# Graph convolution and routed feed-forward on one core: column registers loaded for four groups at once, the W1 norm inside feature tile 4, transposes half a tile later

## The chip, the cores and the metric

The kernel runs on 1 core of one Trainium2 chip. The metric is the device time of one execution in microseconds (us), median of the runs; lower is better.

## The reference

```python
def _gcn_conv(x, W, b, src, dst, inv_sqrt_deg, n_nodes):
    h = x @ W
    norm = inv_sqrt_deg[src] * inv_sqrt_deg[dst]
    msg = h[src] * norm[:, None]
    out = jax.ops.segment_sum(msg, dst, num_segments=n_nodes)
    return out + b
...
h = jax.nn.relu(_gcn_conv(x, W1, b1, ...))      # x: layernorm of (1250, 1024); W1: 1024 x 1500
out = _gcn_conv(h, W2, b2, ...)                 # W2: 1500 x 1024
x = x + out
...
base = jnp.einsum('bcd,od->bco', x, W)          # x: layernorm again; W: 1024 x 1024
proj = _l2norm(xf @ Wp.T + bp, axis=1)          # picks one of 4 low-rank experts per row
...
return base + res                               # added to x
```

There are 1250 nodes and 40,000 edges sorted by target, plus a loop at each node. The inputs are float32.

## The kernel before

The program is written engine by engine, with semaphores by hand; each engine runs its list in the order in which it stands. Matrix products use pairs of float16 numbers (high and low part), so a float32 product is three float16 ones, and every operand is split: ACT writes the high part (`split_hi`, line 1137 for weights), DVE the low part (`split_lo`, line 839). A power-of-two scale taken from a norm comes before each split: squares are summed on ACT, a small matmul on PE adds them over the partitions (`norm_mm`, line 1590), ACT takes the root (line 1128), DVE makes the scale.

**Adjacency matrix (about 14 to 159 us).** The edges are cut into 313 chunks of 128. NG = 45 steps handle one group of up to KG = 7 chunks each, from the last group down. In step `st` PE first makes the scores of group `st + 2` (line 1490, 7 matmuls into one of two PSUM pairs), which ACT turns into one-hot rows by a relu (line 1190); DVE makes the key rows (line 748, a ring of four groups). Then come the chunk products of group `st` (line 1528). A product's PSUM column isn't known before the run, so PE's sequencer reads it from SBUF into registers: `pe.load` (line 1518) reads the n columns of the step's group out of `place_row` (8 places a group) and `snap` (line 1519) makes addresses of them. 40 windows of the matrix share four PSUM banks: `open_window` (line 1503) waits until the window four places on has been copied out (`take`, by DVE at lines 733 and 735, by ACT at 1157 and 1158).

**First product, W1 (159 to 277 us).** For each feature tile f of 8, PE adds up ten parts of six matmuls (`t1_part`, line 1451; t from 9 to 0). From f = 2 on, PE waits until the values of tile f - 2 have left PSUM. For each f DVE takes three values out (line 854), ACT makes the high part and its square (1251, 1254), DVE the low part (860). Between the tiles, in the same engine lists, stand the squares of W1 (f = 0 to 2) and, after the norm, its 16 splits, which `W1_AT` deals out over f: 2, 3, 4, 3, 4 for f = 3 to 7. W1 comes through two stage buffers, and a buffer's next load is issued when DVE has made the low part. Before, `norm_mm(1)` stands on PE between f = 3 and f = 4. The next product (line 1652, 12 tiles) needs, for feature tile k of its first tile, 2(k + 1) splits and the low parts of tile k.

**Second aggregation (574 to 679 us).** For each row tile t of 10, `conv2` adds up ten parts of four matmuls (line 1703; 8.6 us a tile). DVE adds the result to x and makes the layernorm's numbers (936 to 954), ACT writes the normalized rows to the one buffer `val` (1365), `turn` transposes them on PE (line 1695, 8 matmuls of 128 x 128 float32 into banks 6 and 7), ACT and DVE split the result (1351, 961). ACT writes the next rows when the turn before has been done. Before, `turn(t - 1)` stands after conv2 of tile t, and `turn(9)` before the third projection (line 1736).

Of the kernel before, what the change touches and what calls it, by code (L numbers as in the profile page):

```python
# [21 lines left out]
ACT = mybir.ActivationFunctionType  # L22
F32 = mybir.dt.float32
F16 = mybir.dt.float16
I32 = mybir.dt.int32
# [14 lines left out]
NT = -(-N // P)  # L40
# [20 lines left out]
KG = 7  # L61
# [3 lines left out]
NG = -(-NCH // KG)  # L65
# [47 lines left out]
    return step_of(LAST_CHUNK[u])  # L113


FSLOT = 16
FBUFS = 3
NF = -(-NCH // FSLOT)
# [32 lines left out]
SIM_LATER = 5  # L151

SQ1_AT = {0: range(SQ_A, SQ_A + 4), 1: range(SQ_A + 4, SQ_A + 8), 2: range(SQ_A + 8, 2 * FT)}
W1_AT = {f: range(*v) for f, v in {3: (0, 2), 4: (2, 5), 5: (5, 9), 6: (9, 12), 7: (12, 16)}.items()}
W2_AT = {7: (0, 1, 2), 8: (3, 4, 5), 9: (6, 7, 8), 10: (9, 10), 11: (11,)}

def build(nc, x, src_rows, dst_rows, ranges, line, member, W1, b1, W2, b2, WT, WpdT, bp, simT, temp, WuT, out):
    with ExitStack() as ctx:
# [29 lines left out]
        c = Carve(arena2, A2)  # L188
# [3 lines left out]
        c = Carve(arena2, A2)  # L192
# [3 lines left out]
        c = Carve(arena2, A2)  # L196
        hT = [c.take(MT * N).rearrange("p (m d) -> p m d", m=MT) for _ in range(2)]
        c = Carve(arena2, A2)
# [23 lines left out]
        keys = c.take(2 * CROWS).rearrange("p (h j e) -> p h j e", h=2, j=CG)  # L222
        slot_key = c.take(NG * KG * 2).rearrange("p (s two) -> p s two", two=2)
        key_iota = c.take(KEYS)
        place_row = c.take(NG * 8, I32)
        key_col = c.take(CROWS, F32)
        src_col = c.take(CROWS, F32)
        c = Carve(arena4, A4)
# [97 lines left out]
        S_ = Sems()  # L326
# [768 lines left out]
        def _(act):  # L1095
# [64 lines left out]
            def take_rest(u, from_bank, number):  # L1160
# [11 lines left out]
            A(feat[:, :, 2, :], low_i, ACT.Copy).then_inc(S_["feat_made_a"], 1)  # L1172

            act.wait_ge(S_["places_turned"], 1)
            A(place_row[0:1, :].rearrange("p (g i) -> p g i", i=8)[:, :, 0:KG],
              bank[5][0:1, 0:NG * KG].rearrange("p (g i) -> p g i", i=KG), ACT.Copy, scale=2.0)\
                .then_inc(S_["places_made"], 1)

            act.wait_ge(S_["flag_set"], 1)
            bad = act.value_load(flag_i[0:1, 0:1], min_val=0, max_val=P)  # L1180
# [227 lines left out]
        def _(pe):  # L1408
# [37 lines left out]
            def t1_part(f, t, js, first, last):  # L1446
                m = rows(t, N)
                for p, xp in enumerate((xs_hi, xs_lo)):
                    for j in js:
                        n0, n = DSPLIT[j]  # L1450
                        ins = T.matmul(bank[3 * (f % 2) + j][:, 0:n], xp[0:m, t, f * P:(f + 1) * P],  # L1451
                                       adj[0:m, t, n0:n0 + n], start=(first and p == 0), stop=(last and p == 1),
                                       skip_group_check=True)
                return ins
# [15 lines left out]
            pe.wait_ge(S_["flag_set"], 1)  # L1470
            bad = pe.value_load(flag_i[0:1, 0:1], min_val=0, max_val=P)
            with pe.If(bad == 0):
                place = [[pe.alloc_register(f"place{h}_{i}") for i in range(KG)] for h in range(2)]

                def scores(st):

# [36 lines left out]
                for st in range(NG):  # L1513
                    g = NG - 1 - st
                    n = min(KG, NCH - KG * g)
                    if st + AHEAD < NG:
                        scores(st + AHEAD)
                    pe.load(place[st % 2][0:n], place_row[0:1, 8 * g:8 * g + n])
                    at = [pe.snap(r, min_val=512 * WBANK, max_val=512 * (WBANK + WBANKS - 1) + NT * (SUP - 1))
                          for r in place[st % 2][0:n]]  # L1520
                    pe.wait_ge(S_["src_made"], st + 1)
                    pe.wait_ge(S_["key_made"], st + 1)
                    for i in range(n - 1, -1, -1):
                        c = KG * g + i
                        for u in range(NSUP - 1, -1, -1):
                            if FIRST_CHUNK[u] == c:
                                open_window(u)
                        ins = T.matmul(psum[:, bass.ds(at[i], SKEYS)], src_hot[:, KG * st % SRING + i, :],  # L1528
                                       key_hot[:, st % (KRING // KG), i, :], start=False, stop=False,
                                       skip_group_check=True)  # L1530
                        if c in MARKS:
                            ins.then_inc(S_["mains_done"], 1)
# [96 lines left out]
            for f in range(2, FT):  # L1629
                pe.wait_ge(S_["t1_val"], 3 * (f - 1))  # L1630
                for t in range(NT - 1, -1, -1):
                    if t == 0:
                        t1_rest(f)
                    ins = t1_part(f, t, (0, 1, 2), t == NT - 1, t == 0)
                ins.then_inc(S_["t1_mm"], 1)
                if f == 3:
                    norm_mm(1, W1_, B1_ + 1)


            for mt in range(MT):  # L1640
# [67 lines left out]
            for t in range(NT):  # L1708
                if t < 3:
                    pe.wait_ge(S_["z_val"], 2 * (NT - 2 + t))  # L1710
                else:
                    pe.wait_ge(S_["x2_done"], t - 2)
                for s in range(NT):
                    if t == 0:
                        pe.wait_ge(S_["z_lo"], 2 * s + 2)
                    if s == NT - 1:
                        with pe.If(big > 0):
                            pe.wait_ge(S_["rest_in"], 16)
                            for s2 in range(NT):
                                conv2(t, s2, rest2, False, False)  # L1720
                    ins = conv2(t, s, adj, s == 0, s == NT - 1)
                ins.then_inc(S_["o_mm"], 1)
                if t >= 1:
                    turn(t - 1)


            def project(t):
# [11 lines left out]

            pe.wait_ge(S_["stage_lo"], 2 * FT + MT + FT)  # L1740
            for t in range(NT):
                if t == 2:
                    turn(NT - 1)
                project(t)


# [104 lines left out]
```

## Time and profile before

| | |
|---|---|
| median of 3 runs | 833.75 us (833.04 to 833.92) |
| the profiled execution | 831.89 us |
| its span, first to last instruction | 830.1 us |
| PE busy (matmul) | 732.7 us, 88% |
| DVE, ACT, POOL busy | 315.8, 307.5, 110.0 us |
| mean granted TensorE clock | 0.984 |

A busy PE is not PE at its peak: matmuls overlap and their ends are modelled. PE's sequencer (PEq, in some views PEldq) loads registers, branches and waits; these instructions are not counted as busy. A wait is put down to the semaphore that came last, so an engine named there need not be the cause. Time on the chip beside the span is 831.89 - 830.1 = 1.8 us.

### The profile page before, as it was taken

Reading aid. Unit: us, or ns where it says so; the run is one execution under the profiler, and the core shown is the slowest. Engines: PE = TensorE matmul, PEld = TensorE weight load, DVE = VectorE, ACT = ScalarE, POOL = GpSimd, SP = SyncE. Lnnn points to the kernel's source line nnn. Section 1 sums busy time; section 2 is a strip of 40 time slices with the busy share of each in tenths; the row PEclk is TensorE's granted clock in tenths of the full one; section 3 lists DMA queues with packets and bytes.
Section 4 is the critical chain, followed back from the end, with each engine's and each line's share of the span. In section 5 each row is a group of like instructions: output and inputs, shape, how many; then the busy total and the mean of one; then the engine's idle time right before and its main releaser. Section 6 shows DMA issues by size and latency. Waiting matters only on the chain.

```text
span 830.1 us, 11007 instructions
## 1 busy us (share of the span) xinstructions
PE 732.7 (88%) x4182; PEld 410.8 (49%) x4182; DVE 315.8 (38%) x705; ACT 307.5 (37%) x605; POOL 110.0 (13%) x152
## 2 busy tenths in 40 slices
PE   3566656699799899999999999999599999989997
PEld 2455545454454455555644444445245567534443
DVE  6455333333345211124411001002866656953222
ACT  5445443336455475656733124311133225300000
POOL 4227735000000000000000000001900010210000
PEclk9999999999899999999999999999899999999999
DMA  5300000205334412204301013102321022011111
GB/s 186 125 4 2 3 3 2 67 18 158 106 96 124 134 55 100 85 10 128 103 31 28 14 52 106 60 1 98 150 66 59 1 76 88 1 51 51 51 51 45
DMA packets 20269, 53.75 MB, mean 65 GB/s; under 512 B 4151, under 2 KB 6967, under 8 KB 20208
## 3 DMA queue, kind: packets, MB, share of 16 engines
q1 hardware_dynamic: 18256, 46.40, 17.5%
q0 software_dynamic: 1952, 6.49, 2.0%
q8 instruction: 44, 0.72, 0.4%
q14 instruction: 17, 0.14, 0.1%
HBM read 47.52 MB, written 5.12 MB: 63 GB/s over the span
## 4 chain that ended last, share of the span: by engine, by line
PE 70%; ACT 10%; DVE 10%; DMA 5%; issue 3%; SPq 2%; ACTq 0%; POOL 0%; DVEq 0%
PE psum L1675 19%; PE psum L1652 17%; PE psum L1765 10%; PE psum L1703 9%; PE psum L1528 5%; ACT arena L1190 4%; PE psum L1451 4%; DMA stage<-in_W 4%; PE psum L1490 3%; DVE arena L839 2%; DVE arena L991 1%; ACT junk L1254 1%; ACT arena L1137 1%; PE psum L1695 1%; ACT arena L1251 1%
## 5 line engine op out<-in xcount | busy, mean ns | idle before, releaser
L1652 PE MATMUL psum<-arena 128*128 128x417 f16 (+3 forms) x864 | 156.2, 342 | 5.3 <-DVE arena L860 4.4
L1675 PE MATMUL psum<-arena 128*128 128x512 f16 (+1 forms) x720 | 155.9, 379 | 0.0
L1652 PEld LDWEIGHTS psum<-arena 128*128 128x128 f16 (+1 forms) x864 | 86.4, 100 | 74.1 <-DVE arena L860 4.9
L1675 PEld LDWEIGHTS psum<-arena 128*128 128x128 f16 (+1 forms) x720 | 72.2, 101 | 82.6
L1765 PE MATMUL psum<-arena 128*128 128x512 f16 (+1 forms) x480 | 106.0, 381 | 0.6 <-DVE arena L1008 0.6
L1528 PE MATMUL psum<-arena 128*128 128x130 f16 x313 | 50.2, 297 | 46.7 <-ACT arena L1190 38.4
L1451 PE MATMUL psum<-adj,arena 128*128 128x417 f16 (+3 forms) x480 | 89.9, 348 | 0.3 <-issue 0.3
L1703 PE MATMUL psum<-arena,adj 128*128 128x512 f16 (+3 forms) x400 | 89.5, 384 | 0.0
L1765 PEld LDWEIGHTS psum<-arena 128*128 128x128 f16 (+1 forms) x480 | 48.3, 101 | 56.8 <-issue 1.6
L1451 PEld LDWEIGHTS psum<-adj,arena 128*128 128x128 f16 (+1 forms) x480 | 47.3, 99 | 40.3 <-issue 4.1
L595 POOL TENSOR_TENSOR arena<-arena,row_bc 128x1024 f32<-128x1024 f32 (+1 forms) x10 | 23.1, 2346 | 303.4 <-DMA arena<-in_x 303.4
L1703 PEld LDWEIGHTS psum<-arena,adj 128*128 128x128 f16 (+3 forms) x400 | 40.6, 101 | 45.8 <-issue 2.2
L1190 ACT ACTIVATE arena<-psum 128x896 f16<-128x896 f32 (+1 forms) x45 | 41.1, 912 | 59.2 <-PE psum L1490 59.1
L1528 PEld LDWEIGHTS psum<-arena 128*128 128x128 f16 x313 | 33.1, 116 | 60.0 <-issue 57.1
L917 DVE TENSOR_TENSOR arena<-val,arena 128x512 f16<-128x512 f32 (+1 forms) x20 | 13.8, 692 | 127.6 <-ACT arena L1332 127.6
L893 DVE TENSOR_TENSOR arena<-val,arena 128x417 f16<-128x417 f32 (+3 forms) x36 | 21.4, 594 | 94.7 <-ACT arena L1292 94.7
L839 DVE SCALAR_TENSOR_TENSOR arena<-stage,small,arena 128x768 f16<-128x768 f32 (+3 forms) x40 | 39.9, 1028 | 41.5 <-ACT arena L1137 41.5
L1071 DVE SCALAR_TENSOR_TENSOR arena<-psum,small,arena 128x512 f32<-128x512 f32 (+1 forms) x40 | 27.6, 745 | 63.6 <-PE psum L1765 46.1
L1329 ACT ACTIVATE val<-psum,small 128x512 f32<-128x512 f32 (+1 forms) x20 | 13.6, 679 | 98.0 <-PE psum L1675 96.3
L748 DVE TENSOR_TENSOR arena<-arena 128x910 f16<-128x910 f16 x45 | 34.3, 765 | 37.9 <-PE psum L1528 37.9
L1137 ACT ACTIVATE arena<-stage,small 128x768 f16<-128x768 f32 (+3 forms) x40 | 35.8, 928 | 27.4 <-DMA stage<-in_W 26.4
L1490 PE MATMUL psum<-line,arena 128*128 128x128 f16 x313 | 41.6, 309 | 3.1 <-DMA arena<-arena 2.3
(247 smaller groups left out, 698.2 us busy)
## 6 DMA issues: line engine op xcount, KB each, us to landing
stage<-in_W SPq DMA_DIRECT2D x32, 384.0 KB, 3.1
stage<-in_W SPq DMA_DIRECT2D x22, 512.0 KB, 3.4
arena<-in_x SPq DMA_DIRECT2D x18, 512.0 KB, 7.2
stage<-in_WT SPq DMA_DIRECT2D x12, 512.0 KB, 3.6
out<-arena POOLq DMA_DIRECT2D x9, 512.0 KB, 2.9
stage<-in_WpdT SPq DMA_DIRECT2D x16, 135.5 KB, 2.1
adj<-in_WT SPq DMA_DIRECT2D x4, 512.0 KB, 4.3
arena<-arena SPq DMA_DIRECT2D x60, 4.0 KB, 1.8
```

Source lines behind the costliest of these rows:

```text
L748: V.tensor_tensor(key_hot[:, st % (KRING // KG)].rearrange("p s (n two) -> p s n two", two=2), iota_pairs, slot_key[:, KG * g:KG * g + KG, ...
L839: V.scalar_tensor_tensor(lo[0:m], src, pw[0:m, p:p + 1], hi[0:m], ALU.mult, ALU.subtract)\
L1071: ins = V.scalar_tensor_tensor(o, bank[q + j][0:m, :], scale, x2[0:m, t, j * 512:(j + 1) * 512] if first else o, ALU.mult, ALU.add)
L1137: A(hi[0:m], src, ACT.Copy, scale=pw[0:m, p:p + 1]).then_inc(S_["stage_hi"], 1)
L1190: A(src_hot[:, q:q + n, :].rearrange("p s n -> p (s n)"), score[st % 2][:, 0:n * P], ACT.Relu)\
L1451: ins = T.matmul(bank[3 * (f % 2) + j][:, 0:n], xp[0:m, t, f * P:(f + 1) * P], adj[0:m, t, n0:n0 + n], start=(first and p == 0), stop=(las ...
L1490: ins = T.matmul(score[st % 2][:, k:k + P], feat_rows[:, q % FBUFS, f:f + P], line16[:], start=True, stop=True)
L1528: ins = T.matmul(psum[:, bass.ds(at[i], SKEYS)], src_hot[:, KG * st % SRING + i, :], key_hot[:, st % (KRING // KG), i, :], start=False, st ...
L1652: ins = T.matmul(bank[3 * (mt % 2) + j][0:m, 0:n], w1_slot[mt][:, wp, k, 0:m], t1T[tp][:, k, n0:n0 + n], start=(k == 0 and q == 0), stop=( ...
L1675: ins = T.matmul(bank[2 * (t % 3) + j][0:m, :], hT[hp][0:K, k, t * P:t * P + m], w2_slot[k][0:K, wp, j * 512:(j + 1) * 512], start=(k == 0 ...
L1703: ins = T.matmul(bank[2 * ((t + 1) % 3) + j][0:m, :], a[0:K, s, t * P:t * P + m], z[p][0:K, s, j * 512:(j + 1) * 512], start=(first and p ...
L1765: ins = T.matmul(bank[q0 + j][0:m, :], yp[:, k, t * P:t * P + m], wp[:, k, j * 512:(j + 1) * 512], start=(k == 0 and q == 0), stop=(k == F ...
```

## The change

The first part loads the columns of four groups in one instruction, 28 registers, in each fourth step (`LOADED` = 4); `place_row` holds 7 places a group without a gap. The last load holds one group. The second moves `norm_mm(1)` behind the sixth of the ten parts of feature tile 4, and deals the splits of W1 out as 3, 5, 4, 4 over f = 3 to 6. The third puts `turn(t - 2)` behind the sixth part of conv2 tile t; `turn(8)` follows the last tile, after the wait for the split projection weights, `turn(9)` stays where it was.

```diff
+LOADED = 4
...
-W1_AT = {f: range(*v) for f, v in {3: (0, 2), 4: (2, 5), 5: (5, 9), 6: (9, 12), 7: (12, 16)}.items()}
+W1_AT = {f: range(*v) for f, v in {3: (0, 3), 4: (3, 8), 5: (8, 12), 6: (12, 16)}.items()}
...
-        place_row = c.take(NG * 8, I32)
+        place_row = c.take(NG * KG, I32)
...
-            A(place_row[0:1, :].rearrange("p (g i) -> p g i", i=8)[:, :, 0:KG],
-              bank[5][0:1, 0:NG * KG].rearrange("p (g i) -> p g i", i=KG), ACT.Copy, scale=2.0)\
-                .then_inc(S_["places_made"], 1)
+            A(place_row[0:1, :], bank[5][0:1, 0:NG * KG], ACT.Copy, scale=2.0).then_inc(S_["places_made"], 1)
...
-                place = [[pe.alloc_register(f"place{h}_{i}") for i in range(KG)] for h in range(2)]
+                place = [[pe.alloc_register(f"place{h}_{i}") for i in range(KG)] for h in range(LOADED)]
...
-                    pe.load(place[st % 2][0:n], place_row[0:1, 8 * g:8 * g + n])
+                    if st % LOADED == 0:
+                        some = place[max(0, LOADED - 1 - g):]
+                        pe.load([r for part in some for r in part],
+                                place_row[0:1, KG * (g + 1 - len(some)):KG * (g + 1)])
                     at = [pe.snap(r, min_val=512 * WBANK, max_val=512 * (WBANK + WBANKS - 1) + NT * (SUP - 1))
-                          for r in place[st % 2][0:n]]
+                          for r in place[LOADED - 1 - st % LOADED][0:n]]
...
                     ins = t1_part(f, t, (0, 1, 2), t == NT - 1, t == 0)
+                    if f == 4 and t == 4:
+                        norm_mm(1, W1_, B1_ + 1)
                 ins.then_inc(S_["t1_mm"], 1)
-                if f == 3:
-                    norm_mm(1, W1_, B1_ + 1)
...
                     ins = conv2(t, s, adj, s == 0, s == NT - 1)
+                    if t >= 2 and s == NT // 2:
+                        turn(t - 2)
                 ins.then_inc(S_["o_mm"], 1)
-                if t >= 1:
-                    turn(t - 1)
...
             for t in range(NT):
-                if t == 2:
-                    turn(NT - 1)
+                if t in (0, 2):
+                    turn(NT - 2 + t // 2)
                 project(t)
```

The order of the instructions at three places follows. Line numbers of the changed kernel differ by up to two from those before.

PE in the adjacency stage, a step that loads no registers in the changed kernel (step 1). "arena" holds the one-hot and key rows and, for the load, the columns; "ISA" is address arithmetic. Before:

```order
L1490 MATMUL psum<-line,arena 128x128 x7
L1518 TENSOR_LOAD arena
L1519 ISA
L1528 ISA
L1528 MATMUL psum<-arena 128x130
L1528 ISA
```

Changed:

```order
L1489 MATMUL psum<-line,arena 128x128 x7
L1521 ISA
L1530 ISA
L1530 MATMUL psum<-arena 128x130
L1530 ISA
L1530 MATMUL psum<-arena 128x130
```

The load is gone from this step and the chunk products follow the scores directly; steps 0, 4, ..., 44 keep one.

DVE in the W1 stage, from the first splits (f = 3) through the values and low parts of f = 4 to its splits ("arena" of the splits is the weight slot, of the low parts the feature tile). Before:

```order
L839 SCALAR_TENSOR_TENSOR arena<-stage,small,arena 128x6x128 x2
L854 TENSOR_TENSOR val<-psum,row_bc 128x417
L860 TENSOR_TENSOR arena<-val,arena 128x416
L854 TENSOR_TENSOR val<-psum,row_bc 128x417
L860 TENSOR_TENSOR arena<-val,arena 128x417
L854 TENSOR_TENSOR val<-psum,row_bc 128x416
L860 TENSOR_TENSOR arena<-val,arena 128x417
L839 SCALAR_TENSOR_TENSOR arena<-stage,small,arena 128x6x128 x3
```

Changed:

```order
L840 SCALAR_TENSOR_TENSOR arena<-stage,small,arena 128x6x128 x3
L855 TENSOR_TENSOR val<-psum,row_bc 128x417
L861 TENSOR_TENSOR arena<-val,arena 128x416
L855 TENSOR_TENSOR val<-psum,row_bc 128x417
L861 TENSOR_TENSOR arena<-val,arena 128x417
L855 TENSOR_TENSOR val<-psum,row_bc 128x416
L861 TENSOR_TENSOR arena<-val,arena 128x417
L840 SCALAR_TENSOR_TENSOR arena<-stage,small,arena 128x6x128 x5
```

One split moves ahead of the values of f = 4, two more ahead of those of f = 5, and after the values of f = 7 no split is left.

PE in the second aggregation, one conv2 tile with its turn. Before (the 4 matmuls that follow the branch are the tile's last part):

```order
L1703 MATMUL psum<-arena,adj 128x512 x4
L1695 MATMUL psum<-ident,val 128x128 x8
L1703 MATMUL psum<-arena,adj 128x512 x36
L1717 COMPARE_AND_BRANCH
L1703 MATMUL psum<-arena 128x512 x40
```

Changed:

```order
L1705 MATMUL psum<-arena,adj 128x512 x28
L1697 MATMUL psum<-ident,val 128x128 x8
L1705 MATMUL psum<-arena,adj 128x512 x12
L1719 COMPARE_AND_BRANCH
L1705 MATMUL psum<-arena 128x512 x40
```

The turn stood between two tiles; now it stands after 24 of a tile's 40 matmuls (the first 4 of the 28 end the tile before), and turns the rows of one tile further back. The 40 matmuls behind a branch are for matrices with very large entries and don't run here.

## Rows read from the trace of the kernel before

**Rows 1.** Waits of PE: engine, line, releaser: us in total, times, longest.
```profile
PE psum L1528 <- ACT arena L1190: 38.4, 32, 1.3
PE psum L1695 <- ACT val L1365: 8.7, 1, 8.7
...
PE psum L1590 <- ACT junk L1263: 6.0, 1, 6.0
```

**Rows 2.** Register loads by line: count, ns minimum/median/maximum, first and last start us.
```profile
L1518 PEldq TENSOR_LOAD <-arena x41: 1697/1701/1712, 29.0 to 155.7; - x41
...
L1518 PEldq TENSOR_LOAD <-arena x1: 1257/1257/1257, 14.1 to 14.1; - x1
...
L1618 PEldq TENSOR_LOAD <-flag_i x1: 302/302/302, 173.2 to 173.2; - x1
```

**Rows 3.** Timeline of PE: start, us, what, [idle before <-releaser].
```profile
130.65 0.98 PE L1528 MATMUL psum<-arena 128*128 128x130 f16 x7 [1.21 <-ACT arena L1190]
131.49 0.90 PE L1490 MATMUL psum<-line,arena 128*128 128x128 f16 x7
...
154.97 0.97 PE L1528 MATMUL psum<-arena 128*128 128x130 f16 x7 [1.91 <-issue]
```

**Rows 4.** Timeline of PE at 29 us, in the scores of step 4.
```profile
29.00 0.82 PE L1490 MATMUL psum<-line,arena 128*128 128x128 f16 x6 [2.25 <-DMA arena<-arena]
```

**Rows 5.** Branches of PE's sequencer ahead of a feature tile's last part, f = 5 to 7.
```profile
L1595 PEldq COMPARE_BRANCH  x3: 313/313/313, 231.5 to 252.8; - x3
```

**Rows 6.** Busy us (instructions) by stretch: us, PE, PEld, DVE, ACT, POOL, clock, DMA, GB/s.
```profile
29.00:68.00 39.00, 25.37 (x255) 21.67 (x255) 20.03 (x51) 17.24 (x36) 12.44 (x24) 1.00 0.02 3
```

**Rows 7.** Timeline of PE, ACT and DVE in the W1 stage.
```profile
179.24 26.84 PE L1451 MATMUL psum<-adj,arena 128*128 128x417 f16 x150
...
212.13 0.59 PE L1590 MATMUL psum<-small,ones 128*128 128x2 f32 x2 [6.05 <-ACT junk L1263]
...
216.45 1.76 ACT L1137 ACTIVATE arena<-stage,small 128x768 f16<-128x768 f32 x2 [0.97 <-DVE small L822]
...
225.27 0.59 DVE L854 TENSOR_TENSOR val<-psum,row_bc 128x417 f32<-128x417 f32 x1 [5.82 <-PE psum L1451]
...
229.28 1.75 ACT L1137 ACTIVATE arena<-stage,small 128x768 f16<-128x768 f32 x2
...
234.41 0.94 ACT L1137 ACTIVATE arena<-stage,small 128x768 f16<-128x768 f32 x1 [3.38 <-DMA stage<-in_W]
...
236.31 0.58 DVE L854 TENSOR_TENSOR val<-psum,row_bc 128x417 f32<-128x417 f32 x1
...
264.65 1.75 ACT L1137 ACTIVATE arena<-stage,small 128x768 f16<-128x768 f32 x2
...
273.26 0.58 DVE L860 TENSOR_TENSOR arena<-val,arena 128x416 f16<-128x416 f32 x1
273.90 2.90 PE L1652 MATMUL psum<-arena 128*128 128x417 f16 x9 [4.44 <-DVE arena L860]
```

**Rows 8.** Busy us by stretch, columns as in rows 6: stretches of low granted clock.
```profile
274.38:277.78 3.40, 3.40 (x13) 1.78 (x11) 0.46 (x3) 0.17 (x1) 0.45 (x1) 0.50 0.87 296
595.23:605.46 10.23, 5.14 (x16) 2.91 (x17) 7.97 (x12) 2.36 (x4) 7.74 (x6) 0.50 0.28 84
```

**Rows 9.** Timeline of PE and DVE in the second aggregation.
```profile
574.18 17.44 PE L1703 MATMUL psum<-arena,adj 128*128 128x512 f16 x80
...
600.32 1.97 PE L1695 MATMUL psum<-ident,val 128*128 128x128 f32 x8 [8.70 <-ACT val L1365]
...
602.08 10.47 PE L1703 MATMUL psum<-arena,adj 128*128 128x512 f16 x40
...
612.40 1.04 PE L1695 MATMUL psum<-ident,val 128*128 128x128 f32 x8
612.60 1.41 DVE L936 SCALAR_TENSOR_TENSOR arena<-psum,small,arena 128x512 f32<-128x512 f32 x2 [1.95 <-PE psum L1703]
...
620.44 0.90 DVE L839 SCALAR_TENSOR_TENSOR arena<-stage,small,arena 128x271 f16<-128x271 f32 x2
```

## Prediction

> **What bounds the kernel now.** I read the waits of PE first, since PE is busy for 88% of the span and the change moves its instructions: three waits touch the change, 38.4 us in 32 pieces ahead of the chunk products, 8.7 us ahead of the first turn and 6.0 us ahead of `norm_mm(1)` [rows 1]. Then the register loads by line, which are not counted as busy: 45 loads of columns, 1.70 us each from the second on [rows 2]. The timeline shows what they do. From 130.65 chunk products run, at 131.49 scores follow, and the next products come only after 1.21 to 1.9 us of idle PE [rows 3]. The view puts most of that down to ACT's relu, but at 154.97, where no scores and no relu come between, PE waits 1.91 us for nothing that is shown [rows 3]: that is the load, 1.70 us, and address arithmetic. The relu merely ends at about the same time. So PE's sequencer sets the pace of the adjacency stage: from the load at 29.0 to the one at 155.7 are 40 steps, 126.7 us, 3.17 us a step, of which 1.70 are the load and 1.47 the rest [rows 2].
>
> The W1 stage hangs on another chain. PE is free at 179.24 + 26.84 = 206.1 and waits until 212.13 for the sums of squares; later the values, the high and low parts and the 16 splits, in the lists of ACT and DVE, end at about 273.8, and PE waits 4.44 us for them [rows 7]. In the second aggregation PE is free at 574.18 + 17.44 = 591.6 and waits until 600.32 for the first normalized rows [rows 9]. After two of these waits the granted clock is at the lower of its two levels, 1.2 GHz, from 274.38 to 277.78 and from 595.23 to 605.46 [rows 8].
>
> **Part A, column loads.** The first load takes 5 registers (313 = 44 x 7 + 5) and 1.257 us, the others 7 and 1.701 us [rows 2]. The line through both is 0.147 us and 0.222 us a register; a load of one register on the same engine took 0.302 us [rows 2], near the line's 0.37. No row shows 28 registers. The bounds are 1.70 us, if one instruction had one price, and 0.147 + 28 x 0.222 = 6.36 us by the line. I take 6.36, because 5 and 7 registers already differ by two registers' worth, and an instruction of one price would not. Up to 29.0 nothing changes: the first load ends at 14.1 + 6.4 = 20.5 rather than 15.4, steps 0 to 3 follow without a load, and the scores of step 4 wait for a transfer that lands at 29.0 in any case [rows 4]. From there on, 41 x 1.701 = 69.7 us become 10 x 6.36 + 1.70 = 65.3 us, **4.4 us less**.
>
> First, what the row shows: 0.222 us a register and 0.147 us an instruction [rows 2]. The Trainium skill, Runtime: NRT & Kernel Launch, section Instruction fetch mechanics, speaks against this part: a register load costs about 200 ns a register even in bulk. By that alone the same registers cost the same however they are grouped, and the part would bring 0 instead of 4.4 us; no run here shows a load of 28.
>
> Against this stands what the loads covered. In a step without a load PE needs 0.84 us for the products (130.65 to 131.49), some 0.75 us for the scores and about 0.2 us for opening a window [rows 3], 1.8 us, where the sequencer needs 1.47. If all of the difference counted, 30 such steps would cost 30 x 0.33 = 10 us. Most of it won't, as the sequencer runs ahead of PE: it passed the branch of feature tile 7 at 252.8 [rows 5], about 3 us before PE began the six matmuls behind it, which end at 257; what PE is behind it catches up under the next load. What does count are takes that come late. DVE is busy for 20.03 and ACT for 17.24 of 39.0 us, 1.63 and 1.40 us for each of 12.3 steps [rows 6], so both can follow on average, but four steps now come in a bunch, and a window's take can stand behind DVE's statistics or a second take. I choose 3.1 us for this, nearer to 0 than to 10 because both means are under 1.8. Part A: **-1.3 us**, with bounds -4.4 and +6.
>
> **Part B, W1.** PE no longer waits at 206.1: six parts of feature tile 4 (36 matmuls of 26.84 / 150 = 0.179 us) take until 212.5, when the sums are there (212.13), so the norm comes 0.4 us later than before. That costs nothing: ACT's list is busy with the values of f = 3 and then the root until 215.48 (216.45 less 0.97 of idle), some 3 us after the sums, and the splits start at 216.45 either way [rows 7]. PE's 6.0 us are not the gain, because DVE's list ends last: per f a group of values, 4.0 us (225.27 to 229.28), and the splits. Three splits take 7.0 us (229.28 to 236.31), the third waiting for its transfer; each further one waits 3.38 us for a transfer (234.41) and takes about 1.9, so the fourth comes with the third's partner and the fifth 5.3 us after the third: five take 12.3; four took 8.6 (264.65 to 273.26), or 9.0 with the slower transfers of another f [rows 7]. New list: 216.45 + 7.1 (f = 3, three) = 223.6; the values of f = 4 follow at once, since PE now has them at 217.2, where DVE sat idle for 5.82 us until 225.27; + 4.0 + 12.3 (five) = 239.9; + 4.0 + 9.0 (four) = 252.9; + 4.0 + 9.0 = 265.9; + 4.05 for the values and low parts of f = 7 = 269.95. Before it was 273.84: 3.9 us less. PE's new late guest is f = 7, which may start only when the values of f = 5 are out, at 243.3, instead of 238.6; it ends by 256, and the next product starts at 256.3 on f = 6's values. Its last two feature tiles come at 267.4 and 270.0, with pauses of 1.1 and 1.4 us instead of 4.44; the clock should stay at 2.4 GHz, and the 13 matmuls from 274.38, 3.40 us at the lower level [rows 8], take 13 x 0.179 = 2.3 us: 1.0 us more, together 4.9 us. Part B: **-4.9 us**, bounds 0 (each f's transfers 1 us slower) and -6.
>
> **Part C, turns.** PE runs on at 591.6 with tile 2: 24 matmuls of 17.44 / 80 = 0.218 us, to 596.8, and waits there until 600.3, because the rows come from DVE, ACT and POOL, which the change does not touch. Turn 0.9 us (612.40, 1.04 with its tail), 16 matmuls 3.5 us: tile 2 is done at 604.7 instead of 602.08 + 10.47 = 612.5 [rows 9], 7.9 us earlier; 5.2 of these are work under the wait, 2.6 the half clock, which came 3.6 us after PE fell idle; the 3.5 us that remain are too short by that row, and if it falls nevertheless, 2.6 come off. Afterwards a tile and a turn take 9.5 us on PE. DVE's round is 612.60 to 621.34, 8.7 us with a split [rows 9], less without, so it makes up its 6 us of delay by tile 8, and turn(t - 2) meets rows that are ready. The end of the aggregation, the last turn and what follows keep their distances. Part C: **-7.9 us**, bounds -5.3 and -8.
>
> **Sum.** -1.3 - 4.9 - 7.9 = -14.1 us against the profiled execution, 831.89 us (span 830.1 and 1.8 around it): 817.8. The median of the runs is 1.86 us higher; on its scale 833.75 - 14.1 = **819.6 us**. All bounds together: 815.4 to 834.5.
>
> **Rivals.** *A load of any size has one price.* Then 10 loads of 28 take 1.70 us, 46.6 us less than by the line; the steps would be bound by PE, 1.8 us, and part of it goes: with +10 for PE about 783 us. For it: no row has more than 7 registers. Against: the 5-register row. The Trainium skill, DMA: Bandwidth & Descriptors, section Latency and other measured facts, points that way in part: a register load has a floor of about 600 ns, which grouping spreads; by it each of 30 instructions spared would bring 0.6 us, 18 us rather than 4.4. The trace disagrees, with 302 ns for a whole load [rows 2]. *The W1 list gives nothing*, because five splits in a row find slower transfers: 824.5 us. *Slower: the bunch starves.* If scores, relu and takes are a ring that the loads covered, each of the 30 steps without a load takes as long as ring and takes need, not 1.47 us. The parts bring 17.2 us before any such cost, so it decides from 0.57 us a step, at 2.04 us. With 2.5 us it is 833.75 - 17.2 + 31 = 847.5 us. For it: the relu ends within 0.2 us of the load's end. Against: both engines' means are under 1.7 us. *The change doesn't do what it says* can't well be: the listed order shows 12 column loads for 45 and the moved matmuls.
>
> **Chances.** Forecast 0.77; one price 0.08; no gain in W1 0.08; starving 0.07. A measurement of this kernel can tell about 0.2%, 1.7 us, from no change. Faster by more takes the first three, less the forecast's upper tail: 0.89; within 0.2% 0.04; slower the fourth: 0.07. The range holds the forecast and the W1 rival: from 813 (the sum's lower bound and some) to 829 (part A at its worst beside a small W1 gain); outside are the one price, the starving and some 0.05.
>
> **What would show it.** Loads of 28 at 6.2 to 6.5 us, ten from 29 us on, and 45 steps that end 0 to 4 us earlier; a wait of 1.7 us confirms the first rival, and long idle PE between loads the last. No wait at `norm_mm(1)`, from the first split to the last low part of f = 7 some 53.5 us instead of 57.4, and PE's wait ahead of the next product's last feature tile under 2 us. A first turn with a wait of 3 to 4 us and the clock at full level around it, and no wait at later turns. Wrong would be the sum if a turn inside a tile waited each time, or if a step without a load took over 2 us.

## The result and the profile after

The changed kernel takes **818.59 us** (median of 4 runs, 817.61 to 819.38) beside 833.84 us for the kernel before on the same chip (4 runs, 833.04 to 834.36): ratio 0.9817, 95% interval 0.9800 to 0.9834, so 15.3 us faster (13.8 to 16.7). Forecast were 819.6 us. The profiled execution of after took 819.38 us (span 817.6), the slowest of its four; that of before, 831.89 us, lies below all four of its runs. Between these two profiles the difference is 12.5 us, and the sums below are made against it. Lines of after are up to 2 further on than those of before (L1518 is now L1519, L1695 is L1697).

Waits of PE after, columns as in [rows 1]:

```profile
PE psum L1530 <- issue: 60.1, 11, 6.6
PE psum L1502 <- issue: 12.3, 2, 6.2
...
PE psum L1450 <- DVE val L855: 4.5, 1, 4.5
...
PE psum L1697 <- ACT val L1364: 3.5, 1, 3.5
...
PE psum L1654 <- DVE arena L861: 1.2, 1, 1.2
```

The 32 waits ahead of the chunk products have become 11 of up to 6.6 us, put down to "issue" now; the longest, 6.6 us, is as long as a load. The wait at `norm_mm(1)` is gone, that ahead of the next product's last feature tile fell from 4.4 to 1.2 us, the first turn's from 8.7 to 3.5, and one is new: 4.5 us ahead of feature tile 7.

The register loads after (count, ns minimum/median/maximum, first and last start), beside [rows 2]:

```profile
L1519 PEldq TENSOR_LOAD <-arena x12: 1697/6606/6643, 14.4 to 155.0; - x12
```

A load of 28 takes 6.606 us, the last, of 7, still 1.697: 0.234 us for each further register.

PE's timeline after, in the W1 stage and at the first turn, beside [rows 7, 9]:

```profile
211.97 0.28 PE L1592 MATMUL psum<-small,ones 128*128 128x2 f32 x2
212.11 25.77 PE L1450 MATMUL psum<-adj,arena 128*128 128x417 f16 x144
242.43 14.00 PE L1450 MATMUL psum<-adj,arena 98*128 98x417 f16 x60 [4.55 <-DVE val L855]
256.27 11.64 PE L1654 MATMUL psum<-arena 128*128 128x417 f16 x63
269.10 1.77 PE L1654 MATMUL psum<-arena 128*128 128x417 f16 x9 [1.19 <-DVE arena L861]
...
567.72 22.62 PE L1705 MATMUL psum<-arena,adj 128*128 128x512 f16 x104
593.80 1.97 PE L1697 MATMUL psum<-ident,val 128*128 128x128 f32 x8 [3.46 <-ACT val L1364]
595.56 9.56 PE L1705 MATMUL psum<-arena,adj 128*128 128x512 f16 x40
```

The first turn takes 1.97 us, and the 40 matmuls behind it 9.56 us where 40 take 8.80 elsewhere: PE is at the lower level of its clock there. The stretches say so (columns as in [rows 6]; the clock is the third number from the end):

```profile
242.10:248.90 6.80, 6.47 (x19) 2.85 (x20) 2.72 (x4) 3.34 (x8) 0.00 (x0) 0.50 0.36 106
593.68:597.08 3.40, 3.28 (x12) 2.31 (x13) 2.85 (x5) 0.89 (x3) 2.75 (x4) 0.50 0.29 88
```

Three stages of every profile of this study, in us, from the ends of each line's last matmul (old: as in the kernel before; new: as changed):

| kernel | chunk products end at | from there to the end of the next product (line 1652 of before) | second aggregation |
|---|---|---|---|
| before | 158.8 | 259.8 | 104.8 |
| after | 158.2 | 254.0 | 98.6 |
| e1_loads | 159.1 new | 259.8 old | 104.6 old |
| e2_w1 | 159.3 old | 253.4 new | 105.2 old |
| e3_turns | 158.7 old | 261.5 old | 99.8 new |
| e4_line | 118.8 | 253.8 new | 99.0 new |
| e5_two | 136.9 | 253.0 new | 98.6 new |
| e6_line8 | 132.9 | 261.8 old | 105.0 old |
| e7_turn8 | 158.0 new | 255.0 new | 96.7 |
| e8_dealing | 156.8 new | 255.4 | 98.8 new |
| e9_adds | 157.8 new | 253.3 new | 93.4 |
| e10_eight | 118.1 | 253.8 new | 93.4 |
| e12_both | 118.9 | 253.4 new | 93.4 |
| e13_order | 159.1 old | 262.5 old | 98.6 |

Before to after, the stages bring 0.7, 5.8 and 6.2 us; what follows them moved by 0.1. What follows is not in the table, and it differs between the profiles: 149.3 to 149.4 us where the granted clock stays up until the last 3 us, 150.9 to 151.1 where it falls once before for 3.4 us (before and after among them), 152.5 where it falls for 6.8 (e9, e10). So 3.4 us at the lower level cost some 1.6 us.

### The profile page after: what moved, and what is told of

The parts are those of the page before. It is cut to its first block, busy times and chain, and to the rows that moved or that the text cites. A ratio compares the mean times of both kernels' runs of the same rounds, so it can differ in the third digit from the quotient of the medians.

```text
span 817.6 us, 10974 instructions
## 1 busy us (share of the span) xinstructions
PE 712.4 (87%) x4182; PEld 402.7 (49%) x4182; DVE 314.7 (38%) x705; ACT 304.7 (37%) x605; POOL 110.9 (14%) x152
## 4 chain that ended last, share of the span: by engine, by line
PE 66%; DVE 12%; issue 9%; ACT 8%; DMA 4%; POOL 1%; DVEq 0%; ACTq 0%; POOLq 0%
PE psum L1677 19%; PE psum L1654 17%; PE psum L1767 10%; PE psum L1705 8%; DMA stage<-in_W 4%; PE psum L1530 3%; PE psum L1489 2%; PE psum L1450 2%; DVE arena L840 2%; ACT junk L1253 2%; ACT arena L1138 2%; DVE arena L992 1%; ACT arena L1250 1%; PE psum L1697 1%; ACT arena L1189 1%
## 5 line engine op out<-in xcount | busy, mean ns | idle before, releaser
L1530 PE MATMUL psum<-arena 128*128 128x130 f16 x313 | 44.7, 279 | 60.1 <-issue 60.1
L918 DVE TENSOR_TENSOR arena<-val,arena 128x512 f16<-128x512 f32 (+1 forms) x20 | 13.8, 692 | 127.6 <-ACT arena L1331 127.6
L1530 PEld LDWEIGHTS psum<-arena 128*128 128x128 f16 x313 | 31.2, 125 | 63.6 <-issue 62.3
L1116 ACT ACTIVATE junk<-stage 128x1024 bf16<-128x1024 f32 (+3 forms) x44 | 38.0, 863 | 15.7 <-DMA stage<-in_W 8.7
```

The source lines that it names most:

```text
L1116: A(junk[0:m, 0:n], src[0:m, 0:n], ACT.Square, accum_out=ss[0:m, q:q + 1])\
```

## Experiments: each part alone

**e1_loads**: the kernel before with part A alone.

```diff
-                    pe.load(place[st % 2][0:n], place_row[0:1, 8 * g:8 * g + n])
+                    if st % LOADED == 0:
...
+                        pe.load([r for part in some for r in part],
+                                place_row[0:1, KG * (g + 1 - len(some)):KG * (g + 1)])
```

> Part A alone: four groups of columns a load, W1 and the turns as before. Theory (a load costs by the register, and what it used to cover comes back between the loads): loads of 28 at 6.6 us, feature tiles 0 and 1 of the first aggregation end about 0.7 us earlier than before, and the whole is 0.5 to 1.5 us faster (0.1 to 0.2%), no more than a measurement can just tell. Rival (the grouping gives more than the profile of the changed kernel shows, because its execution was the slowest of four): 2.5 us or more. If A alone is slower, the gains of the other two parts are larger than their stages show.

Measured: 832.86 us, ratio 0.9992 (0.9981 to 1.0003), 0.7 us less at the mean and not told apart from nothing. In the table the products end at 158.0 us on average with loads of 28 off a multiple (five kernels) and at 159.0 with the old loads (four): about 1 us.

**e2_w1**: part B alone, the place of `norm_mm(1)` and the new `W1_AT`.

> Part B alone: W1's sum inside feature tile 4 and the 16 splits dealt 3, 5, 4, 4. Theory (the lists of DVE and ACT set the end, and PE's wait at the sum was not the gain): no wait at the sum, a new wait of 4 to 5 us before feature tile 7, the first tile of the next product ends 5.5 to 6 us earlier, and so does the whole. Rival (part of the gain in the complete change came from the loads, which let the stage begin earlier and colder): 4.5 us or less.

Measured: 826.73 us, ratio 0.9922 (0.9904 to 0.9941): 6.5 us less (4.9 to 8.0). The new wait ahead of feature tile 7 is there, 4.3 us, and the next product's first tile ends at 271.36 instead of 276.80: 5.4 us earlier. In the table the stage takes 259.8 to 262.5 us with the old W1 list and 253.0 to 255.0 with the new one, so one pair of profiles tells the gain to some 2 us only.

**e3_turns**: part C alone.

> Part C alone: turns two tiles behind, in the middle of a tile. Theory: the first turn still waits about 3.5 us, the granted clock falls to its lower level during that wait or just after it and stays there for 3.4 us, and the whole is 6 to 6.5 us faster. Rival (the clock fell only because of what the other two parts did to the engine's load before): the clock stays at its upper level around the first turn, and the gain is 7.9 us, as predicted.

Measured: 826.14 us, ratio 0.9907 (0.9887 to 0.9926): 7.8 us less (6.2 to 9.4). The wait is 3.46 us again and the clock fell again, for longer:

```profile
600.60:607.40 6.80, 5.56 (x17) 3.06 (x18) 4.63 (x11) 2.31 (x4) 3.87 (x4) 0.50 0.45 137
```

so the fall doesn't hang on the other two parts. In this profile, the slowest of its four runs, the aggregation gained 5.0 us where after gained 6.2: the length of the dip differs from one kernel to the next. The three parts alone add up to 14.9 us by their ratios; together they bring 15.3. Nothing here shows that they touch each other.

## Experiments: what a load costs

**e4_line**: after, and the row of columns 8 bytes further on.

```diff
+        c.take(4)
         place_row = c.take(NG * KG, I32)
```

> The changed kernel with the row of columns moved by 8 bytes, so that each of the ten loads of 28 from the second on begins at a multiple of 16 bytes. Theory 1 (a price for each register): loads stay at 6.6 us and the time is the same, within 1 us. Theory 2 (the sequencer fetches 16 bytes at once where they lie in one line of 16, and the rows were laid across it): a load of 28 costs that of 7 fetches, near 1.7 us, the last load, which begins off a multiple, stays at about 1.7 us, and ten loads save 49 us of the sequencer's time; the stage is then bound by PE and its takes, 20 to 40 us faster.

Measured: **778.50 us**, ratio 0.9351 (0.9328 to 0.9373), 40 us below after. The loads:

```profile
L1520 PEldq TENSOR_LOAD <-arena x12: 1713/1873/1895, 14.3 to 115.7; - x12
```

(Counted from the start of `arena4` in words of 4 bytes, the row of after begins at word 8711 and its loads at words 8998, 8970 and so on, each 8 bytes past a multiple of 16. In e4 they begin at 9000, 8972 and so on, every second one at a multiple of 32 bytes too, and all take 1.87 to 1.90 us; so a multiple of 16 is enough.) Theory 2 holds: 28 registers in 1.873 us, while the last load, of 7 and off a multiple, takes 1.713. PE's sequencer no longer sets the pace; the waits of PE in the stage are a mixture of the relu, POOL's additions into the matrix (line 558), the loads and the key rows:

```profile
PE psum L1531 <- ACT arena L1190: 9.4, 6, 1.9
PE psum L1442 <- POOL adj L558: 7.6, 3, 3.9
...
PE psum L1531 <- issue: 3.4, 2, 2.0
PE psum L1531 <- DVE arena L750: 3.2, 2, 1.7
```

**e5_two**: after with `LOADED = 2`.

> The changed kernel with two groups a load: 23 loads, 14 registers each but the last. By the layout every second load, the first among them, begins at a multiple of 16 bytes, the others 8 bytes off one. Theory (what counts is where the row begins): loads take turns between 3.3 us (14 x 0.233 and a little, off a multiple) and 0.9 to 1.4 us (three fetches of four registers and one or two more). Rival (28 registers made the difference, not the place): all alike, 3.3 us. By the theory the sequencer spends about 47 us on loads where the changed kernel spends 66, and the time falls 10 to 19 us below the changed kernel's, to between 799 and 809; by the rival it stays within 2 us of it.

Measured: 797.35 us, ratio 0.9579 (0.9560 to 0.9599). The loads but the last take turns, 1.33 to 1.36 and 3.34 to 3.38 us; two neighbours:

```profile
L1519 PEldq TENSOR_LOAD <-arena x2: 1336/2339/3342, 28.8 to 33.2; - x2
```

The same 14 registers cost 1.336 or 3.342 us by the place of their row alone. The rival falls.

**e6_line8**: the kernel before, and the row 4 bytes further on, nothing else.

```diff
+        c.take(2)
         place_row = c.take(NG * 8, I32)
```

> The kernel before with nothing but its row of columns moved by 4 bytes: a load of 7 registers for each group as it was, each now beginning at a multiple of 32 bytes. Theory: a load takes 0.5 to 0.6 us if the last three registers come in one fetch, about 1.0 us if they come one by one, instead of 1.70; the steps are then bound by PE and the takes, and the stage ends 35 to 42 us earlier, as with the loads of 28, because either way the sequencer is no longer the bound: total 790 to 800. Rival (alignment needs the grouping to pay): loads still over 1.4 us, total over 820.

Measured: 807.20 us, ratio 0.9690 (0.9674 to 0.9706), between theory and rival.

```profile
L1519 PEldq TENSOR_LOAD <-arena x45: 615/1057/1090, 14.4 to 130.4; - x45
```

The load is as the theory has it for registers that come one by one after the first four (1.057 us; the first load, of 5, 0.615). Its sentence on the total was wrong: from the load at 29.31 to that at 130.41 a step takes 2.53 us, which is 1.06 for the load and the 1.47 that the prediction found beside it, so the sequencer still sets the pace. Beside loads of 7 on a multiple, grouping does pay: the products end at 132.9 us here and at 118.8 in e4.

**e10_eight**: e9 (below) with a load of 8 registers for each group, of which the last holds a copy that nothing uses.

```diff
-                    if st % LOADED == 0:
...
+                    pe.load(place[st % 2], place_row[0:1, 8 * g:8 * g + 8])
```

> The additions of e9, and one load of 8 registers a group (the eighth is not used), each at a multiple of 32 bytes: two fetches. Theory (about 0.12 us and 0.23 to 0.27 us a fetch): 0.6 us a load, 27 us for all; the sequencer needs 2.07 us a step, the loads no longer come in bunches, and the stage of the chunk products ends within 4 us of the kernel with loads of 28 at multiples of 16 bytes (118.8 us), so the total is 770 to 778. Rival (without the bunches' rest DVE and POOL hold up each step): the stage ends later than 123.

Measured: 775.35 us, ratio 0.9294 (0.9265 to 0.9324).

```profile
L1524 PEldq TENSOR_LOAD <-arena x45: 587/590/610, 14.2 to 116.1; - x45
```

Eight registers in 0.590 us, less than five off a multiple (1.257 [rows 2]). The products end at 118.1 us, as with loads of 28 on a multiple (118.8 and 118.9): once loads are cheap, grouping brings nothing more, and bunches cost nothing that can be seen. If a row that starts at a multiple of 16 bytes is fetched four registers at a time, and all the rest one by one, the loads of all kernels fall in line by their number of fetches:

| fetches | load | us |
|---|---|---|
| 2 | 8 or 5 registers, on a multiple | 0.590, 0.615 |
| 4 | 7, on | 1.057 |
| 5 | 14, on; 5, off | 1.336; 1.257 |
| 7 | 28, on; 7, off | 1.873; 1.701 |
| 14 | 14, off | 3.342 |
| 28 | 28, off | 6.606 |

The loads that begin off a multiple do so by 4, 8 or 12 bytes (1.713 us for 7 in e4, 6.606 for 28 in after, 1.701 for 7 in before). That is 0.23 us a fetch of one and 0.26 us a fetch of four (from 0.590 to 1.873 in five fetches). Fetches themselves are in no trace; the counts are read from these times.

## Experiments: W1 and the first turn

**e8_dealing**: after with the old dealing of the splits.

```diff
-W1_AT = {f: range(*v) for f, v in {3: (0, 3), 4: (3, 8), 5: (8, 12), 6: (12, 16)}.items()}
+W1_AT = {f: range(*v) for f, v in {3: (0, 2), 4: (2, 5), 5: (5, 9), 6: (9, 12), 7: (12, 16)}.items()}
```

> The changed kernel with the splits of W1 dealt as before the change (2, 3, 4, 3, 4 from feature tile 3 to 7), the sum still inside feature tile 4. Theory (the place of the sum brings the gain, since it lets DVE take the values of feature tile 4 some 5 us earlier; the dealing mostly moves the wait about): the list ends about 1 us later than in the changed kernel, but the values of feature tile 5 come out some 7 us earlier, so the wait of 4.5 us ahead of feature tile 7 and the half clock after it go; total within 1.5 us of the changed kernel. Rival (the new dealing carries the gain): 3 us or more slower than the changed kernel.

Measured: 818.49 us, ratio 0.9838 (0.9815 to 0.9861): as after. The wait ahead of feature tile 7 goes, and comes back ahead of the next product:

```profile
239.70 9.76 PE L1450 MATMUL psum<-adj,arena 128*128 128x417 f16 x54
249.30 9.78 PE L1654 MATMUL psum<-arena 128*128 128x417 f16 x54
261.46 1.76 PE L1654 MATMUL psum<-arena 128*128 128x417 f16 x9 [2.38 <-DVE arena L840]
267.75 3.15 PE L1654 MATMUL psum<-arena 128*128 128x417 f16 x9 [4.53 <-DVE arena L861]
```

The product's first tile ends at 270.91 us, in after at 270.87. The splits begin later here, since the sums of squares come later; first split of e8 and of after:

```profile
217.09 1.76 ACT L1138 ACTIVATE arena<-stage,small 128x768 f16<-128x768 f32 x2 [0.97 <-DVE small L823]
```

```profile
216.07 1.76 ACT L1138 ACTIVATE arena<-stage,small 128x768 f16<-128x768 f32 x2 [0.97 <-DVE small L823]
```

From there to the end of that tile it is 53.8 us in e8, 54.8 in after and 60.3 in before. So part B's gain is the place of the sum; the dealing moves the wait about. One sentence of the theory was wrong: DVE's list ends at 267.69 us, 1.3 earlier than in after and not 1 later. The last wait takes that back, because the clock falls in it (9 matmuls in 3.15 us instead of 1.77).

**e7_turn8**: after with the first turn after source tile 8.

```diff
-                    if t >= 2 and s == NT // 2:
+                    if t >= 2 and s == (8 if t == 2 else NT // 2):
```

> The changed kernel with the first turn 12 matmuls later in tile 2, after source tile 8. Theory (PE's idle time ahead of the first turn makes the clock fall, and its work could cover that): the wait falls from 3.46 us to about 0.9, the clock stays at its upper level around the first turn, tile 2 ends 4.3 us earlier (12 matmuls of 0.218 us and 1.7 us of clock), of which the second turn gives back some 0.5 us by a wait for its row: 3.8 us faster than the changed kernel, about 815. Rival (the clock falls whatever PE's wait is): about 2 us faster.

Measured: 817.65 us, ratio 0.9820 (0.9803 to 0.9837): not told apart from after.

```profile
594.59 1.09 PE L1697 MATMUL psum<-ident,val 128*128 128x128 f32 x8 [0.87 <-ACT val L1364]
595.52 6.21 PE L1705 MATMUL psum<-arena,adj 98*128 98x512 f16 x28
603.64 1.16 PE L1697 MATMUL psum<-ident,val 128*128 128x128 f32 x8 [1.91 <-DVE arena L962]
```

The wait is 0.87 us and the clock stayed at 1.00 (no lower stretch from 248.63 to 811.83), so it is PE's idle time that the fall follows; the second turn's wait of 1.91 us brought none either. But the aggregation gained 2.0 us, not 3.8: the second turn now waits 1.91 us for the low parts of the first, which DVE makes only after the second tile's rows. PE's gain ran into DVE's list. So the question became why DVE is late.

**e9_adds**: after, with POOL's ten additions of b2 to x spread out.

```diff
+ADD_AFTER = {1: 1, 3: 2, 6: 3}
...
             for t in range(NT):
                 m = rows(t, N)
+                if t in ADD_AFTER:
+                    gp.wait_ge(S_["y_made"], ADD_AFTER[t])
                 gp.wait_ge(xr_in[t], 16)
```

In after, POOL and DVE stand like this:

```profile
571.67 23.08 POOL L596 TENSOR_TENSOR arena<-arena,row_bc 128x1024 f32<-128x1024 f32 x10 [301.64 <-DMA arena<-in_x]
```

```profile
572.10 0.15 DVE L823 TENSOR_SCALAR small<-small 128x1 int32<-128x1 int32 x1
572.29 1.75 DVE L818 TENSOR_SCALAR small<-small 128x2 f32<-128x2 f32 x1
574.08 2.27 DVE L819 TENSOR_SCALAR small<-small 128x2 int32<-128x2 int32 x1
...
585.61 2.27 DVE L951 TENSOR_TENSOR cols<-cols,small 128x1 f32<-128x1 f32 x1
587.91 0.15 DVE L952 TENSOR_SCALAR cols<-cols 128x1 f32<-128x1 f32 x1
588.09 2.08 DVE L953 TENSOR_TENSOR small<-small,cols 128x1 f32<-128x1 f32 x1
```

> The changed kernel with POOL's ten additions of b2 to x spread out: tile 0 at once, tiles 1 and 2 after the first normalized row, 3 to 5 after the second, 6 to 9 after the third. In the changed kernel they run in one piece, 23.1 us from 571.67 on, and in that stretch eight small instructions of DVE ahead of the first row take 0.7 to 2.3 us each, 15.7 us together, where the same lines take 0.15 to 0.2 outside it. Theory (DVE waits for POOL there, and that, not DVE's own work, makes the first row late): these eight take 3 us or less together, the first row is ready 10 us earlier, the first turn waits for nothing, the clock does not fall there, and the time is 5 us below the changed kernel's (3.5 of wait and 1.7 of clock). Rival (the small instructions are slow for another reason, such as first use): they stay at 2 us, the first turn waits as long as before, the same time as the changed kernel's.

Measured: 813.33 us, ratio 0.9756 (0.9733 to 0.9778), 5.3 us below after by the medians. DVE and PE of e9 (lines are 3 further on):

```profile
573.06 0.17 DVE L822 TENSOR_SCALAR small<-small 128x2 int32<-128x2 int32 x1
...
579.46 0.16 DVE L954 TENSOR_TENSOR cols<-cols,small 128x1 f32<-128x1 f32 x1
...
582.11 4.78 DVE L843 SCALAR_TENSOR_TENSOR arena<-stage,small,arena 128x271 f16<-128x271 f32 x2 [1.73 <-ACT arena L1141]
```

```profile
566.65 22.62 PE L1708 MATMUL psum<-arena,adj 128*128 128x512 f16 x104
589.10 1.04 PE L1700 MATMUL psum<-ident,val 128*128 128x128 f32 x8
589.98 8.80 PE L1708 MATMUL psum<-arena,adj 128*128 128x512 f16 x40
```

The eight instructions take 3.0 us instead of 15.7; PE runs from matmul to turn with no wait, at the upper level of the clock, and the aggregation takes 93.4 us. What now stands behind POOL are two splits, 4.78 us instead of 1.27. The Trainium skill, SBUF — State Buffer, section SBUF: two separate sides, says why only some of DVE's instructions are slow: DVE and GpSimd (POOL) share one pair of ports; an instruction of DVE that works in a mode with both ports, or that reads two operands from SBUF beside a GpSimd instruction that reads there too, contends for it, and whichever begins first holds the pair for its whole instruction. The trace agrees: each of the eight ends within 0.1 us of the end of one of POOL's ten, taken as equal parts of the 23.08 us; L951 and L953 read two operands and take 2.27 and 2.08 us, about one of POOL's 2.34 us, while L952, with one operand, takes 0.15 us between them.

**e13_order**: the kernel before, with only POOL's additions spread out.

> The kernel before, its turns after each tile as they were, with nothing but POOL's additions spread out as in e9. Theory (the turns' old place cost PE 8.7 us only because DVE stood behind POOL's additions): the first row is ready at about 582 on the clock of e9's profile, 2 us before PE ends tile 1, so the first turn waits for nothing in the old place too; the second aggregation, from the last product matmul to its own last, takes 93.4 us as in e9 instead of 104.8, and the time falls by 11.4 us to about 822. Rival (the old place is worse in itself, since each turn must wait for the row of the tile just before): later turns wait, the aggregation takes 96 us or more, and the time is 825 or above.

Measured: 827.84 us, ratio 0.9936 (0.9915 to 0.9957): the numbers of the rival, but not its reason. The first turn waits for nothing, as the theory has it, and the next three wait. From the fifth on none in this stage does, in the same old place:

```profile
594.40 1.04 PE L1698 MATMUL psum<-ident,val 128*128 128x128 f32 x8
...
604.75 1.16 PE L1698 MATMUL psum<-ident,val 128*128 128x128 f32 x8 [0.68 <-DVE arena L964]
...
616.01 1.16 PE L1698 MATMUL psum<-ident,val 128*128 128x128 f32 x8 [1.46 <-DVE arena L964]
...
628.03 1.16 PE L1698 MATMUL psum<-ident,val 128*128 128x128 f32 x8 [2.23 <-DVE arena L964]
...
637.67 1.04 PE L1698 MATMUL psum<-ident,val 128*128 128x128 f32 x8
```

The waits are for the low parts of the turn before, not for the row of the tile just before. They come while POOL's spread additions run (592.22 to 624.43 us); in that stretch a pair of splits in DVE's list takes 3.5 to 4.8 us, behind it 0.90:

```profile
592.59 4.78 DVE L842 SCALAR_TENSOR_TENSOR arena<-stage,small,arena 128x271 f16<-128x271 f32 x2 [1.73 <-ACT arena L1140]
...
628.40 0.90 DVE L842 SCALAR_TENSOR_TENSOR arena<-stage,small,arena 128x271 f16<-128x271 f32 x2
```

So it is POOL again, and not the old place in itself. Turns two tiles behind have a tile's slack there: 93.4 us against 98.6. Beside the spread additions part C keeps 5.2 us of worth; no run shows what it would be worth with POOL's additions out of this stage.

**e12_both**: e9 and e4 together.

> The additions of e9 in the kernel whose loads of 28 begin at multiples of 16 bytes. If the two stages are independent, its 778.5 us fall by as much as e9 falls below the changed kernel: about 773 by the theory of e9, 778 by its rival.

Measured: **774.28 us**, ratio 0.9291 (0.9273 to 0.9310), 44 us below after and 59 below before, and 4.2 below e4 by the medians, near the 5.3 that e9 brought. It beats both kernels; e10 with 775.35 us is not told apart from it.

## Why the prediction was right, point by point

- **Part A, forecast -1.3 us: 0.7 less in the profile, 0.7 (1.6 less to 0.3 more) alone.** The sign and the smallness were right, and both terms were too large. "I take 6.36": 28 registers took 6.606 us, since the further registers cost 0.234, not 0.222, so from 28.9 us on the loads save 1.9 us where 4.4 were forecast. "I choose 3.1 us" for takes that come late: between the loads after needs 1.3 us more than before. A likely reason that it is so little, not tested by itself, came from the runs: with the old loads the granted clock is at its lower level through the whole stage, and with the bunches it changes between its levels (0.50 in e2_w1, whose stage is the old one, and in e3_turns; below e2_w1, then after):

```profile
30.00:118.00 88.00, 56.29 (x548) 47.24 (x546) 40.22 (x86) 42.62 (x77) 45.93 (x60) 0.50 0.01 3
```

```profile
30.00:118.00 88.00, 43.57 (x537) 41.47 (x538) 39.41 (x86) 37.42 (x73) 46.47 (x59) 0.70 0.01 3
```

  PE is busy for 12.7 us less with nearly the same work, which can pay for steps that no load covers. The 1.00 in [rows 6] was no measurement: the record of the clock of before begins at 161.73 us, and its PE is busy for 55.96 us in this stretch, much as e2's. For the same reason the mean of 0.984 stands too high; more than half of the other runs of this kernel show 0.90.
- **The rule that was weighed** (The Trainium skill, Runtime: NRT & Kernel Launch, section Instruction fetch mechanics: about 200 ns a register even in bulk) came close for this change: 234 ns, and a part that brings next to nothing. The Trainium skill has the figure beside the loads that the runtime itself puts in, and for the row of columns it is not the whole of it: e4 shows 67 ns a register (1.873 us for 28).
- **The rival of one price** for a load of any size fell with the 6.6 us. By chance its total, 783 us, is near what e4 reached by another mechanism, 778.5.
- **Part B, forecast -4.9 us: 5.8 in the profile, 6.5 (4.9 to 8.0) alone.** The chain was right: no wait at the sum, DVE's list ends last, the last feature tile waits 1.19 us, the clock stays up there, and f = 7 became the late guest. From the first split to the last low part it takes 53.0 us (53.5 forecast, 57.4 before), 4.4 less where 3.9 were forecast. From the last feature tile to the end of the product it takes 1.7 us less, where 1.0 was forecast for the clock; the splits began 0.3 us later after the chunk products. Not forecast was the clock's fall in that new wait (0.50 from 242.10 to 248.90), by which the 60 matmuls take 14.0 instead of 10.7 us. It cost nothing: f = 7 is done at 256.4 us, and DVE, still at splits, takes its values only 8.6 us later:

```profile
264.99 0.58 DVE L855 TENSOR_TENSOR val<-psum,row_bc 128x417 f32<-128x417 f32 x1
```

  The prediction gave one price for the moved sum and the new dealing together; e8 shows that the dealing is worth nothing beside the moved sum.
- **Part C, forecast -7.9 us: 6.2 in the profile, 7.8 (6.2 to 9.4) alone.** The wait that remains was right (3.5 us, measured 3.46). The step that failed is "the 3.5 us that remain are too short": PE fell idle at 590.34 and the clock fell at 593.68, 3.3 us later, in the last moment of the wait. The trace of before had a row that spoke against it. The prediction found the lower level after two of three waits, but it followed all three: PE fell idle at 206.1 [rows 7], ahead of the sum, and the clock fell 3.4 us later:

```profile
209.52:216.34 6.82, 4.21 (x13) 2.06 (x14) 2.38 (x8) 5.06 (x18) 0.00 (x0) 0.50 0.46 124
```

  The turn and the 40 matmuls behind it took 0.9 and 0.8 us more; without them it would have been 7.9. The prediction had that as "if it falls nevertheless, 2.6 come off"; it was 1.7.
- **The sum**, -14.1 us, lies between the profiles' 12.5 and the runs' 15.3; too much for A and C and too little for B nearly cancelled.
- **The slower rival**, a bunch that starves, needed 2.04 us per step beside the loads; after shows 1.50 (60.0 us in 40 steps).

## What to carry to other kernels

Before regrouping instructions that cost by the piece, look at where their data begin: here 8 bytes of padding brought 40 us on top of the regrouping, and 4 bytes 26 us without it; the regrouping itself brought under 1.6. When an engine's wait ends on another engine's small instructions, compare these with the same lines elsewhere in the trace; a factor of ten in them can point to a third engine that stands in the way, as it did here. And a wait that is nearly covered can still cost the clock, so count what follows it as well.

## What was not expected of the hardware

- A register load is paid by the place of its row: 14 registers take 1.336 us from a multiple of 16 bytes and 3.342 us from 8 bytes beside one.
- The clock fell in or just behind waits of PE of 3.3 to 3.7 us ahead of the first turn (after, e3, e4, e5, e8) and in one of 4.55 us, and not with waits of 0.87 and 1.91 us (e7) or 2.23 us (e13). The stretch at the lower level that followed the first turn's wait was 3.4 us long in after, 6.8 in e3 and 10.2 in before [rows 8], where the wait had been 8.70.
- Ten additions on POOL made eight small instructions of DVE last 15.7 us together; seven of the same lines take under 0.2 us each in e9.
